# Another issue order for the eight units of a first attention layer

## The chip, the cores and the metric

One core of one Trainium2 chip runs the whole program. The metric is the device time of one execution in microseconds (us), as a median over executions. Five engines work beside each other and each executes its own instructions strictly in the order written: TensorE (PE), VectorE (DVE), ScalarE (ACT), GpSimd (POOL) and SyncE (SP, which issues transfers here). They meet only at semaphores.

## The reference, cut to what matters

The program is a gated network of four blocks, each an attention layer and a mixture of experts, on 8 sequences of 256 tokens with 256 features. The change lies in the attention of the first block alone:

```python
x = x + tanh(g_xattn[0]) * xattn(layernorm(x), ctx)
def xattn(n, ctx):                  # per sequence, one head of width 256, 1/16 = 1/sqrt(256)
    A  = softmax(causal((n@Wq) @ (n@Wk).T / 16)) @ (n@Wv)
    h  = LN(A + n)                  # with gamma and beta
    cA = softmax((h@Wcq) @ (ctx@Wck).T / 16) @ (ctx@Wcv)
    h2 = LN(cA + h)
    return relu(LN(relu(h2@W1 + b1) + h2))
```

The excerpt leaves out shapes and the epsilons. After this layer comes the first mixture of experts, then three more pairs of layers.

## The kernel before

`single_phase` (L2117) computes this layer. One unit k, of NK = 8, is one sequence: NT = 2 tiles of 128 tokens. There are NU = 4 sets of buffers, so unit k uses set u = k % 4 in round i = k // 4.

A unit is a chain of 17 products, the list `PRODUCTS` (L2131). nT, cT, pT, hT, cpT and h2T are "turns": four transposes on PE. The other eleven are twelve matmuls each, because every operand is held as a high and a low part (`mm3`, L91). After a product in `SPLIT`, ACT copies the result from PSUM as the high part (L2351) and DVE subtracts to get the low part (L2412; L2410 for QT and cQT); then PE may use it. S and cS are scores: DVE takes the extreme (L2420, L2425), ACT the exponential with its sum (L2357). A and cA are divided by that sum and added to the residual on DVE (L2437), and F gets its bias, its relu and its residual there (L2443, L2446).

Four steps of a unit are a layer norm: "n" (of x), the one after A, the one after cA, and "tail" after F. Each begins on DVE (L2367, L2370, L2372), goes to POOL for the power -0.5 (L2464) and back to DVE for the bias (L2379; L2394 for n); DVE waits there, and everything behind it on DVE waits too. ACT then scales the rows (L2333 for n, L2339 for the others). Behind A and cA, POOL multiplies by gamma and adds beta (L2472, L2474): these scaled steps are named "A*" and "cA*", and the turns hT and h2T need them. Behind the tail, "tail*" is the same two operations, then relu times the gate (L2481) and the sum into x (L2483).

The order of all this is set by numbers. `when(k, name)` is the place of the name in `PRODUCTS` plus 17/4 = 4.25 places for every unit; "n" stands at the place of cA plus 0.5 minus 17, the tail 1.5 places into the next round. PE and DVE follow `ORDER`, the steps sorted by `when`. ACT and POOL follow `SCALED`, which also has the starred steps, each 0.4 places behind its own step. On POOL a step n, A, cA or tail is its power, and a starred step is its two or four operations. PSUM has two banks for each set, so a product also waits until the one two places before it in its unit has been read (`before`, L2256 and after, the `used` counts).

In the middle of the phase one period of this order, with the starred steps, is

```
tail1 hT3 cA*2 cKT4 n6 tail*1 KT5 h2T2 cQT3 pT4 cT5 F2 cS3 A4 V5 A*4 nT6 cpT3 cV4 S5 QT6 cA3
```

where cA2 is the step just before tail1, and the next period begins with tail2. SP stores each turned context for a later layer and loads the next one; after the last store it writes zeros over `rows_x` (L2228) for the mixture of experts.

Of the kernel before, what the change touches and what calls it, by code (L numbers as in the profile page):

```python
# [26 lines left out]
S = 256  # L27
# [2076 lines left out]
def attention_layer(nc, G, I, layer, w=None):  # L2104
    if layer == 0:
        single_phase(nc, G, I, "att0", {n: I["L0_xattn_" + n] for n in ("Wq", "Wk", "Wv", "Wcq", "Wck", "Wcv", "W1")},
                     (I["L0_xattn_gamma"], I["L0_xattn_beta"], I["L0_xattn_b1"]))
    if layer == 1:
        small_phase(nc, G, I, "att1", 1, head_sources(I, 1), w, I["mask1"], (I["L1_bq"], I["L1_bk"], I["L1_bv"]), True)
    if layer == 2:  # L2110
        small_phase(nc, G, I, "att2", 2, head_sources(I, 2), w, I["mask2"], (I["L2_xattn_bq"], I["L2_xattn_bk"], I["L2_xattn_bv"]), False)
    if layer == 3:
        heads_phase(nc, G, I, "att3", 3, head_sources(I, 3), w,
                    (I["L3_xattn_ln_gamma"], I["L3_xattn_ln_beta"]), I["L3_xattn_gate"])


def single_phase(nc, G, I, name, weights, rows):  # L2117
# [8 lines left out]
    NU, NT = 4, 2  # L2126
# [1 line left out]
    scale = -1.0 / 16.0  # L2128
    W = {"Wq": 0, "Wk": 1, "Wv": 2, "Wcq": 3, "Wck": 4, "Wcv": 5, "W1": 6}

    PRODUCTS = ["nT", "QT", "KT", "cT", "V", "S", "cKT", "pT", "A", "cV", "hT", "cQT", "cS", "cpT", "cA", "h2T", "F"]  # L2131
    NP = len(PRODUCTS)
    at = PRODUCTS.index
    SPLIT = [p for p in PRODUCTS if p not in ("S", "A", "cS", "cA", "F")]
    NK = T // NT
    PER_UNIT = NT // TB
    when = lambda k, name: k * NP / NU + {"n": at("cA") + 0.5 - NP, "tail": NP + at("QT") + 0.5}.get(name, at(name) if name in PRODUCTS else 0)
    scaled_at = lambda k, name: when(k, name) + 0.4
    ORDER = sorted(((when(k, name), k, name) for k in range(NK) for name in ["n", "tail", *PRODUCTS]), key=lambda s: s[:2])
    SCALED = sorted(ORDER + [(scaled_at(k, name), k, name + "*") for k in range(NK) for name in ("A", "cA", "tail")], key=lambda s: s[:2])  # L2140
    ROWS = {"hT": 1, "h2T": 2}

    with ExitStack() as ctx:
        A = Alloc(nc, ctx, name)
# [8 lines left out]
        xT, QT, KT, V, pT, cT = (hl_u(n) for n in ("xT", "QT", "KT", "V", "pT", "cT"))  # L2153
# [37 lines left out]
        with nc.Block() as block:  # L2191
# [41 lines left out]
            def _(pe):  # L2233
# [31 lines left out]
                for _, k, name in ORDER:  # L2265
                    u, i = k % NU, k // NU
                    if k == 0 and name in USES:
                        pe.wait_ge(w_lo, SPLIT_ORDER.index(USES[name]) + 1)
                    if name in PRODUCTS:
                        if name == "nT":  # L2270
# [246 lines left out]
```

## Time and profile before

| what | us |
|---|---|
| median of 3 runs (3142.7 to 3169.62) | 3147.03 |
| the profiled execution | 3147.17 |
| its span, first to last instruction | 3145.4 |
| the first attention layer in that span | 0 to 285.86 |
| the first instructions of the layer after it | 287.2 |

The layer is a ninth of the span. Its units overlap; a barrier of all engines ends it, so a microsecond more or less in it moves all that follows. In the rows below, a row of the timeline gives the start and the duration in us, the engine, the line, the operation and its tiles (set numbers left out), how many instructions were merged, and in brackets how long the engine had been idle and what released it.

### The profile page before, as it was taken

What the parts mean: (1) busy time and instruction counts of PE and PEld (TensorE: products, weight loads), DVE (VectorE), ACT (ScalarE), POOL (GpSimd) and SP (SyncE); (2) the same over time, 40 slices, a digit from 0 to 9 for tenths busy, and PEclk for the clock granted to TensorE, in tenths of its full rate; (3) what the DMA queues carried; (4) which work ended last, traced back from release to release, by engine and by line L of the source; (5) the groups of instructions that cost most, each with busy time, mean ns of one, the idle gap of its engine ahead of it and who ended that gap; (6) DMA issues with size and microseconds to landing.
All of it is one profiled execution on the core that took longest, in us unless ns stands there. A gap on an engine that the chain in (4) does not pass through costs nothing. (4 is left out here: it accounts for less than half of the span.)

```text
span 3145.4 us, 56454 instructions
## 1 busy us (share of the span) xinstructions
PE 2594.7 (82%) x18271; PEld 2374.6 (75%) x18272; DVE 1532.9 (49%) x3601; ACT 1275.5 (41%) x3136; POOL 1314.2 (42%) x1261
## 2 busy tenths in 40 slices
PE   6774469379979999938997979999689998899992
PEld 6763468179978888828997867888578988789982
DVE  4663545566635344445553233433478776343332
ACT  3442135044533333304553433444367665433330
POOL 1445461664320847041001646540446664266313
PEclk8885689599979999969997889999899999799996
DMA  3031254300010434120000634330511110033312
GB/s 106 24 121 47 79 166 137 103 21 15 15 32 23 134 103 142 33 76 22 15 15 28 236 108 120 110 96 26 191 41 41 55 41 17 25 118 118 113 45 89
DMA packets 136994, 239.85 MB, mean 76 GB/s; under 512 B 17664, under 2 KB 85532, under 8 KB 134544
## 3 DMA queue, kind: packets, MB, share of 16 engines
q1 hardware_dynamic: 62320, 133.82, 13.7%
q10 hardware_dynamic: 60576, 64.88, 6.2%
q0 software_dynamic: 13824, 37.53, 3.9%
q8 instruction: 167, 2.74, 0.4%
q14 instruction: 107, 0.88, 0.1%
HBM read 162.35 MB, written 73.79 MB: 75 GB/s over the span
## 5 line engine op out<-in xcount | busy, mean ns | idle before, releaser
L564 ACT ACTIVATE moe_act<-moe_gu 128x256 f32<-128x256 f32 (+1 forms) x431 | 189.4, 439 | 610.6 <-PE moe_gu L95 610.4
L323 POOL TENSOR_TENSOR moe_wlo<-moe_raw,moe_whi 128x768 fp32r<-128x768 f32 (+1 forms) x170 | 342.1, 2012 | 36.6 <-issue 12.9
L847 DVE TENSOR_TENSOR moe_h<-moe_act,moe_gu 128x256 f32<-128x256 f32 x321 | 134.9, 420 | 370.0 <-ACT moe_act L564 361.4
L352 POOL DMA_INDIRECT moe_whi<-rows_y,moe_slot_r x144 | 138.6, 962 | 416.4 <-DMA rows_y<-moe_y 373.7
L93 PE MATMUL moe_yp<-moe_whi,moe_hThi 128*128 (+1 forms) x926 | 291.1, 314 | 8.4 <-DVE moe_hTlo L863 8.2
L93 PE MATMUL moe_gu<-moe_whi,moe_xThi 128*128 (+2 forms) x706 | 281.0, 398 | 0.0
L95 PE MATMUL moe_gu<-moe_whi,moe_xTlo 128*128 (+2 forms) x706 | 265.6, 376 | 0.0
L94 PE MATMUL moe_gu<-moe_wlo,moe_xThi 128*128 (+2 forms) x706 | 265.4, 376 | 0.0
L94 PE MATMUL moe_yp<-moe_wlo,moe_hThi 128*128 (+1 forms) x926 | 261.3, 282 | 0.0
L321 POOL CAST moe_whi<-moe_raw 128x768 fp32r<-128x768 f32 (+1 forms) x170 | 152.5, 897 | 259.3 <-DMA moe_raw<-in_moe_w 258.8
L95 PE MATMUL moe_yp<-moe_whi,moe_hTlo 128*128 (+1 forms) x926 | 260.6, 281 | 0.0
L863 DVE TENSOR_TENSOR moe_hTlo<-moe_tp,moe_hThi 128x256 fp32r<-128x256 f32 (+1 forms) x275 | 145.3, 528 | 233.0 <-ACT moe_hThi L570 232.0
L1845 ACT ACTIVATE att_p<-att_t 128x384 f32<-128x384 f32 (+1 forms) x256 | 139.3, 544 | 247.9 <-PE att_t L1739 127.1
L1763 PE MATMUL att_o<-att_vp,att_p 128*128 128x17 f32 x1792 | 233.9, 261 | 0.0
L1763 PEld LDWEIGHTS att_o<-att_vp,att_p 128*128 128x128 f32 x1792 | 229.8, 198 | 0.1
L1508 POOL TENSOR_TENSOR att_p<-att_p,att_ri 128x512 f32<-128x512 f32 x128 | 148.9, 1166 | 160.5 <-DVE att_ri L1409 159.2
L336 POOL DMA_INDIRECT rows_x<-moe_n_all,moe_slot_w x112 | 109.8, 981 | 225.3 <-DVEq L824 192.1
L570 ACT ACTIVATE moe_hThi<-moe_tp 128x256 fp32r<-128x256 f32 (+1 forms) x353 | 157.9, 447 | 97.6 <-PE moe_tp L417 49.9
L93 PEld LDWEIGHTS moe_yp<-moe_whi,moe_hThi 128*128 128x128 f32 x926 | 175.7, 190 | 11.5 <-DVE moe_hTlo L863 8.9
L94 PEld LDWEIGHTS moe_yp<-moe_wlo,moe_hThi 128*128 128x128 f32 x926 | 176.7, 191 | 0.0
L95 PEld LDWEIGHTS moe_yp<-moe_whi,moe_hTlo 128*128 128x128 f32 x926 | 175.3, 189 | 0.0
L95 PEld LDWEIGHTS moe_gu<-moe_whi,moe_xTlo 128*128 128x128 f32 x706 | 135.5, 192 | 24.9
(486 smaller groups left out, 8101.0 us busy)
## 6 DMA issues: line engine op xcount, KB each, us to landing
moe_raw<-in_moe_w SPq DMA_DIRECT2D x118, 384.0 KB, 3.2
moe_raw<-in_moe_w SPq DMA_DIRECT2D x52, 512.0 KB, 4.3
moe_xr<-rows_x ACTq DMA_DIRECT2D x69, 256.0 KB, 2.8
rows_y<-moe_y ACTq DMA_DIRECT2D x69, 256.0 KB, 2.1
rows_x<-att_zeros SPq DMA_DIRECT2D x16, 512.0 KB, 6.0
kd<-moe_wlo ACTq DMA_DIRECT2D x32, 256.0 KB, 3.7
vd<-moe_wlo ACTq DMA_DIRECT2D x32, 256.0 KB, 4.0
w_wk_hi<-kd SPq DMA_DIRECT2D x8, 1024.0 KB, 4.8
```

Of the source, the lines that this page charges most:

```text
L93: pe.matmul(out, lhs[0], rhs[0], start=first, stop=False, **kw)
L94: pe.matmul(out, lhs[0], rhs[1], start=False, stop=False, **kw)
L95: return pe.matmul(out, lhs[1], rhs[0], start=False, stop=last, **kw)
L321: pool.tensor_copy(hi_, cols)
L323: pool.tensor_tensor(lo_, cols, hi_.bitcast(F32), ALU.subtract).then_inc(w_done, 1)
L352: pool.indirect_dma_start(out=gath[t % NGA][:, k, :], out_offset=None, in_=rows_y[0:ROWS, :], in_offset=bass.IndirectOffsetOnAxis(ap=slot_ ...
L564: act.activation(act_sb[i % 2][:, :], gu[i % 2][:, 0:HC], func).then_inc(act_done, 1)
L570: act.activation(hT[0][i % 2][:, :, :], tp[i % 2][:, 0:CG * P].rearrange("p (c n) -> p c n", c=CG), ACT.Relu if biases else ACT.Copy).then ...
L863: v.tensor_tensor(hT[1][i % 2][:, :, :], src, hi_, ALU.subtract).then_inc(hT_lo, 1)
L1508: pool.tensor_tensor(p_sb[s % 4][:, :, :], p_sb[s % 4][:, :, :], ri[:, s % 4, :].rearrange("p (t o) -> p t o", o=1).broadcast_to([P, TB, S ...
L1763: mm = pe.matmul(out[:, t, g, :], p[:, at:at + P], v[:, c, h, :], start=(not rotary and g == 0 and i == 0), stop=(i == len(blocks) - 1), s ...
L1845: act.activation(p_sb[s % 3][:, :], t_ps[s % 2][:, 0:QB], ACT.Exp).then_inc(e_done, 1)
```

## The change

It sorts the same steps into another order. No operation, no tile and no transfer is added or taken away.

```diff
-    PRODUCTS = ["nT", "QT", "KT", "cT", "V", "S", "cKT", "pT", "A", "cV", "hT", "cQT", "cS", "cpT", "cA", "h2T", "F"]
+    PRODUCTS = ["nT", "QT", "KT", "V", "S", "cT", "pT", "A", "cKT", "cV", "hT", "cQT", "cS", "cpT", "cA", "h2T", "F"]
...
-    when = lambda k, name: k * NP / NU + {"n": at("cA") + 0.5 - NP, "tail": NP + at("QT") + 0.5}.get(name, at(name) if name in PRODUCTS else 0)
+    PLACE = {p: float(i) for i, p in enumerate(PRODUCTS)}
+    PLACE.update(cpT=13.3, cA=14.3, h2T=16.0, F=16.6)
+    when = lambda k, name: k * NP / NU + {"n": PLACE["cA"] + 0.5 - NP, "tail": NP + PLACE["QT"] + 0.5, **PLACE}[name]
```

In a unit, the turn of the context (cT) now stands behind the scores S, and its keys (cKT) behind A. The turn cpT and the product cA come 0.3 places later, h2T 1.0 and F 0.6 places later; n, which hangs on the place of cA, comes 0.3 later too. One period of the new order, by the same formulas, with the starred steps where POOL and ACT have them:

```
tail1 hT3 cA2 pT4 tail*1 cA*2 KT5 n6 cQT3 A4 V5 A*4 h2T2 cS3 cKT4 F2 S5 nT6 cV4 cpT3 cT5 QT6
```

The numbers that sort the middle of it are 22.75 for tail1, 22.80 for cA2, 23.15 for tail\*1, 23.20 for cA\*2 and 23.30 for n6; before they were 22.75, 22.50, 23.15, 22.90 and 23.00. The order is the same in every period; the last units have no successors, so n, nT, QT, KT and so on are missing from the last periods.

## Rows read from the trace of the kernel before

**Rows 1.** Busy time in a stretch of about one period.

```profile
core 0: us, PE busy (x) PEld busy (x) DVE busy (x) ACT busy (x) POOL busy (x), PEclk, DMA share, GB/s
105.00:133.50 28.50, 21.77 (x161) 20.99 (x160) 18.33 (x51) 12.41 (x28) 13.77 (x12) 0.88 0.05 19
```

**Rows 2.** Who waited for whom, 0 to 245: us, times, longest.

```profile
PE att_ps L2237 <- POOL att_h L2474: 34.0, 6, 6.1
```

**Rows 3.** Timeline of PE: two pairs of matmuls, and the turn h2T of unit 1.

```profile
44.19 0.41 PE L94 MATMUL att_ps<-att_V_lo,att_pT_hi 128*128 128x256 f32 x1
44.40 0.41 PE L95 MATMUL att_ps<-att_V_hi,att_pT_lo 128*128 128x256 f32 x1
...
49.99 0.28 PE L95 MATMUL att_ps<-att_w_hi,att_cT_lo 128*128 128x256 f32 x1
50.11 0.28 PE L93 MATMUL att_ps<-att_w_hi,att_cT_hi 128*128 128x256 f32 x1
...
111.69 1.09 PE L2237 MATMUL att_ps<-g_ident,att_h 128*128 128x128 f32 x4 [5.73 <-POOL att_h L2474]
```

**Rows 4.** Timeline of DVE in one period: F, A, V, nT, QT, cA, tail and n.

```profile
119.26 0.69 DVE L2443 TENSOR_TENSOR att_a<-att_ps,att_b 128x512 f32<-128x512 f32 x1
...
120.81 0.69 DVE L2425 TENSOR_REDUCE att_nm<-att_ps 128x2 f32<-128x512 f32 x1
122.14 0.87 DVE L2437 SCALAR_TENSOR_TENSOR att_a<-att_ps,att_ri,att_n 128x256 f32<-128x256 f32 x2 [0.64 <-PE att_ps L95]
...
125.34 0.68 DVE L2412 TENSOR_TENSOR att_V_lo<-att_ps,att_V_hi 128x512 fp32r<-128x512 f32 x1
127.06 0.69 DVE L2412 TENSOR_TENSOR att_xT_lo<-att_ps,att_xT_hi 128x512 fp32r<-128x512 f32 x1 [1.04 <-ACT att_xT_hi L2351]
...
131.34 0.69 DVE L2410 SCALAR_TENSOR_TENSOR att_QT_lo<-att_ps,att_QT_hi 128x512 fp32r<-128x512 f32 x1 [1.64 <-ACT att_QT_hi L2351]
...
137.24 1.21 DVE L2379 SCALAR_TENSOR_TENSOR att_nb<-att_mv,att_rstd 128x2 f32<-128x2 f32 x1 [0.81 <-POOL att_rstd L2464]
...
141.69 0.16 DVE L2394 SCALAR_TENSOR_TENSOR att_n_nb<-att_n_mv,att_n_rstd 128x2 f32<-128x2 f32 x1 [0.82 <-POOL att_n_rstd L2464]
```

**Rows 5.** Timeline of ACT: n, then tail\*, then the next copy.

```profile
113.60 1.09 ACT L2333 ACTIVATE att_n<-g_x,att_n_nb,att_n_rstd 128x256 f32<-128x256 f32 x2 [5.09 <-DVE att_n_nb L2394]
114.60 1.08 ACT L2339 ACTIVATE att_a<-att_a,att_nb,att_rstd 128x256 f32<-128x256 f32 x2
115.58 0.57 ACT L2351 ACTIVATE att_KT_hi<-att_ps 128x512 fp32r<-128x512 f32 x1
```

**Rows 6.** Timeline of POOL: tail\* from first to last operation, a power, cA\*, n's power.

```profile
115.75 1.27 POOL L2472 TENSOR_TENSOR att_a<-att_a,att_gamma 128x512 f32<-128x512 f32 x1 [2.39 <-ACT att_a L2339]
...
120.80 1.29 POOL L2483 TENSOR_TENSOR g_x<-g_x,att_a 128x512 f32<-128x512 f32 x1
...
136.51 0.69 POOL L2464 TENSOR_TENSOR att_rstd<-att_tmp,att_minus_half 128x2 f32<-128x2 f32 x1 [1.50 <-DVE att_tmp L2372]
137.17 1.26 POOL L2472 TENSOR_TENSOR att_a<-att_a,att_gamma 128x512 f32<-128x512 f32 x1
138.58 1.27 POOL L2474 TENSOR_TENSOR att_h<-att_a,att_beta 128x512 f32<-128x512 f32 x1
140.96 0.70 POOL L2464 TENSOR_TENSOR att_n_rstd<-att_n_tmp,att_minus_half 128x2 f32<-128x2 f32 x1 [1.11 <-DVE att_n_tmp L2372]
```

**Rows 7.** Starts of the tails of units 0, 3 and 7 on DVE.

```profile
106.82 0.74 DVE L2367 BATCH_NORM_STATS2 att_bn<-att_a 128x6 f32<-128x256 f32 x2
...
191.67 0.74 DVE L2367 BATCH_NORM_STATS2 att_bn<-att_a 128x6 f32<-128x256 f32 x2
...
276.11 0.75 DVE L2367 BATCH_NORM_STATS2 att_bn<-att_a 128x6 f32<-128x256 f32 x2
```

**Rows 8.** The last operation of the layer, on POOL, and SP's zeros.

```profile
284.60 1.26 POOL L2483 TENSOR_TENSOR g_x<-g_x,att_a 128x512 f32<-128x512 f32 x1
...
206.19 21.82 SPq L2228 DMA_DIRECT2D rows_x<-att_zeros  x16
```

## The prediction, before the changed kernel was run

> **What bounds the kernel now.** I read the stretches of busy time first, then the waits, then the timeline of one period engine by engine, and last the starts of the tails, which mark the periods. In 28.5 us, about one period, no engine is full: PE 21.8, DVE 18.3, POOL 13.8, ACT 12.4 us busy [rows 1]. So the layer is bound by waits between engines that each keep their order. The list of waits shows the great one on PE: six times the turn h2T waits for the rows that POOL writes, 34.0 us together [rows 2], 5.73 us in the period shown [rows 3]. After it PE runs at the lower of its clocks (1.2 GHz) for a few us: there matmuls start 0.21 us apart, at 2.4 GHz 0.12 us [rows 3]. The tails of units 0 and 3 start at 106.82 and 191.67 on DVE [rows 7], so a period is 84.85 / 3 = 28.28 us. The layer ends at 284.60 + 1.26 = 285.86 us [rows 8].
>
> **What the change removes.** The wait at h2T has a chain behind it: cA on PE, the norm on DVE, POOL's power, ACT's scaling, POOL's gamma and beta. Before, three steps of PE (hT, cKT, KT) stand between cA and h2T, two products of twelve matmuls (12 x 0.12 = 1.4 us each) and a turn. Now there are pT, KT, cQT, A and V: four products and a turn, some 3 us more cover. That is a real gain for PE. It can show only if the chain is no longer than before.
>
> **What it adds: a place in POOL's queue.** The starred steps follow at 0.4 places. Before, cA\*2 (22.90) stood ahead of n6 (23.00), and tail\*1 (23.15) behind both. Now tail\*1 (23.15) is ahead of cA\*2 (23.20), and n6 (23.30) is behind both. POOL works in order. Its tail\* takes 120.80 + 1.29 - 115.75 = 6.34 us, and cA\* 138.58 + 1.27 - 137.17 = 2.68 us [rows 6]. So h2T's rows come 6.3 us later than their own chain would allow, and the power of the next n, on which DVE waits with everything behind it, comes 9.0 us later. Before, that power was waited for only 0.82 us [rows 4]. Behind n on DVE stand cQT's low part, A with its norm, V, h2T and cS; behind n on ACT the copy of cQT. So the long chain of the period now runs through n on POOL, and I follow it around once, from the end X of one n's power to the next. Durations are those of the old rows; steps without a row are named.
>
> - To A on DVE: bias, ACT's n (its next instruction 1.0 us after it starts), ACT's copy of cQT (0.57) and its low part: X + 2.45 us [rows 4, 5].
> - A until V's low part is 125.34 - 122.14 = 3.20 us. Then h2T's low part waits, as nT's did, for ACT, which is busy with A\*: 127.06 - 125.34 = 1.72 us. With 0.6 for itself: X + 7.97 [rows 4].
> - cS 0.69, then 1.64 until the next low part (cKT) is released by ACT, which does the exponential first, then 0.6 for that: X + 10.9. The same wait of 1.64 stands before QT's low part now [rows 4].
> - F 120.81 - 119.26 = 1.55 [rows 4], S some 0.7: X + 13.15. Then ACT's exponential and the copy of nT, 1.64 again, and 0.69 for its low part: X + 15.5.
> - PE's QT 1.7, ACT's copy 0.6, the low part 0.6: X + 18.5, and the next tail starts.
> - The tail is a norm without the division: 3.2 - 0.97 = 2.2 us; hT's low part 0.6; cA until its power has ended 3.1: X + 24.4.
> - POOL's tail\* 6.3, cA\* 2.7, the power 0.8 with its start: X + 34.2 us.
>
> This period is 34.2 us against 28.28. All else fits beside it: DVE is then ready for n's bias at about X + 29.4 and stands for 4.8 us, PE's h2T comes at X + 33.4, and DVE's busy time of 18.3 is not near the limit.
>
> One thing of the trace works against cA as well, but is covered. The tail's bias takes 1.21 us where the same kind takes 0.16, because POOL's gamma starts at 137.17, just before the bias at 137.24 [rows 4, 6]. After the change it is cA's bias that meets a gamma; 1.05 us later on DVE costs nothing, since cA\* waits for tail\* anyway. (The Trainium skill, SBUF — State Buffer, "Who interferes with whom" and the list ahead of it, calls the port that DVE and POOL share an exclusive lock, held for the whole instruction; the row agrees, and by that rule too the sum stays as it is.)
>
> **The three parts of the layer.** I carried these durations through the new order by hand.
>
> Fill, to the tail of unit 0. The first V needed KT's low part by its bank; now it needs only QT's, and n1 stands behind KT0. So S0 starts about 24.5. This is mostly given back: V0's copy is then behind n1 on ACT, and QT1, QT2, QT3, QT4 start about 32, 50, 72 and 99 us, as before within 2 us. The tail follows QT at once in the new order, where cA's norm stood between. I get it at 102.1 against 106.82 [rows 7]: -4.7 us, between -8 and 0, since this is the longest stretch worked.
>
> Three periods, from the tail of unit 0 to that of unit 3: in each n5, n6 or n7 stands behind a tail\*. 3 x 34.2 = 102.6 against 84.85 us [rows 7]: +17.8, between +8 (if half the loss were met by slack) and +28 (if PE's low clock reaches into QT).
>
> Drain, from the tail of unit 3: before 285.86 - 191.67 = 94.2 us [rows 7, 8]. No n is left, so after cA\* it is the power of A that waits on POOL, until 15.7 us after the tail instead of 11.3; the rest of that period is then 12.4 us, in all 28.1. The next two have no V or S any more: 25.7 and 23.0. In the last pair cA7 stands behind tail6 on DVE, and h2T7 behind tail\*6 on POOL, with nothing left to cover either: 22.3 from tail to tail. From the last tail to the end 285.86 - 276.11 = 9.75, unchanged [rows 7, 8]. The sum is 108.8, so +14.6 us, between +5 and +20.
>
> Sum: -4.7 + 17.8 + 14.6 = +27.7 us. The profiled execution took 3147.17 us, 1.8 us beside its span, and lies on the median of 3147.03. Everything behind the layer's barrier moves with it: 3147.2 + 27.7 = 3174.9, I say **3175 us**.
>
> **Moved at no cost.** SP's queue: the stores and loads of the context come a few us later, a period before their use. After the last store SP issues the zeros, from 206.19 for 21.8 us now [rows 8]; the last cT is then turned near 232, so they are issued until some 256 and must land before the layer's end near 313. If that cover of over 50 us were gone, each us would count. No bank is reused sooner than it was read: cT now needs V's, cKT needs pT's bank read, both steps long done in the order.
>
> **Rivals.**
>
> The gain for PE decides. If h2T's rows came in time in the new order, the stall of 5.7 us and the low clock behind it (about 2 us) would go from each of some five periods: 5 x 7.7 = 38, to 3147 - 38 = 3109 us. It speaks for this that this wait is the only long one on PE [rows 2, 3]. Against it stands POOL: it would need tail\* to be done before cA's rows are scaled, thus a tail some 6 us ahead of cA, and the two are neighbours on DVE. It decides where the centre of cA comes later than tail's by over 6.3 us. 8%.
>
> It cancels. The better fill and a drain no longer than before meet the loss, when half of POOL's 9 us falls into time in which DVE would wait in any case: 17.8 / 2 - 8 to 17.8 - 4.7 less some drain, near 3152 us. 14%.
>
> The low clock stays. PE now stops twice in a period, before A (for pT's low part, after cA's norm) and at h2T. If it stays at 1.2 GHz between, the products from cS to QT take 2.6 to 2.9 us each instead of 1.4 to 1.7, and QT ends 4 us later: 3 x 4.2 + 2 x 3 = +19 on my sum, 3194 us. For it: the turn behind the stall runs at the low clock, its four transposes taking 1.09 us [rows 3]; against it: the granted clock of the old period is 0.88 in spite of its stall [rows 1]. (The Trainium skill, TensorE: Matmul & The Clock Gate, Part 1, says that "the default state is throttled, and activity releases the throttle"; by it more stops give more time at the lower clock.) 18%.
>
> That the change doesn't reorder POOL at all can't be: its queue is written from the same sorted list.
>
> **How the numbers follow.** My sum, 60%, spreads over 3160 to 3190. With 8% at 3109, 14% at 3152 and 18% at 3194, the range that leaves out no more than 2 in 10 is 3146 to 3200: it drops the fast case and the ends of the others. About 1%, 31 us, is what a measurement of this kernel tells from no change. Slower by over 1% (above 3178.5) are the low clock and four tenths of my sum: 0.42. Faster by over 1%: 0.08. Within 1%: 0.50.
>
> **What would show it.** In the changed profile: tails of units 0 to 3 some 34 us apart; on POOL four operations of tail\* right before cA\*'s two and n's power right after; on DVE n's bias idle some 5 us for that power; PE's h2T waiting for POOL as long as before or longer; 22 us between the last two tails. I am wrong if the tails come under 28 us apart, if DVE's wait for n's power stays under 1 us, or if the first tail starts after 107 us.

## The result and the profile after

The changed kernel takes 3189.59 us (median of 4 runs, 3165.32 to 3198.91) against 3146.89 us for the kernel before (4 runs): ratio 1.0118, 95% interval 1.0079 to 1.0156. It was run again unaltered, 12 runs beside 29 of the kernel before: 3182.34 against 3153.20 us, ratio 1.0079 (1.0049 to 1.0109). So it is slower, by 37 us by the first ratio and 25 us by the second, and the forecast of +27.7 us (a ratio of 1.0088) lies in both intervals. A ratio of 1.01 lies in both too, so it stays open whether the change costs more or less than 1%. Executions of one kernel differ by some 30 us; the two profiled ones of the changed kernel differ by 10.4 us (3165.32 and 3175.68), and only 2.3 of these lie in the layer. So what the change itself did is read from the layer, in the first of them, whose span is 3163.5 us.

The timeline of DVE after, as in [rows 4, 7], with the tails of units 0, 1, 2, 3 and 7:

```profile
100.07 0.74 DVE L2369 BATCH_NORM_STATS2 att_bn<-att_a 128x6 f32<-128x256 f32 x2
...
134.02 0.74 DVE L2369 BATCH_NORM_STATS2 att_bn<-att_a 128x6 f32<-128x256 f32 x2
...
139.91 1.21 DVE L2381 SCALAR_TENSOR_TENSOR att_nb<-att_mv,att_rstd 128x2 f32<-128x2 f32 x1 [0.81 <-POOL att_rstd L2466]
...
144.52 0.21 DVE L2374 TENSOR_SCALAR att_n_tmp<-att_n_mv 128x2 f32<-128x2 f32 x1
149.45 0.16 DVE L2396 SCALAR_TENSOR_TENSOR att_n_nb<-att_n_mv,att_n_rstd 128x2 f32<-128x2 f32 x1 [4.72 <-POOL att_n_rstd L2466]
151.25 0.69 DVE L2412 SCALAR_TENSOR_TENSOR att_QT_lo<-att_ps,att_QT_hi 128x512 fp32r<-128x512 f32 x1 [1.64 <-ACT att_QT_hi L2353]
...
155.01 0.68 DVE L2414 TENSOR_TENSOR att_V_lo<-att_ps,att_V_hi 128x512 fp32r<-128x512 f32 x1
156.74 0.69 DVE L2414 TENSOR_TENSOR att_xT_lo<-att_ps,att_xT_hi 128x512 fp32r<-128x512 f32 x1 [1.04 <-ACT att_xT_hi L2353]
...
159.60 0.69 DVE L2414 TENSOR_TENSOR att_KT_lo<-att_ps,att_KT_hi 128x512 fp32r<-128x512 f32 x1 [1.58 <-ACT att_KT_hi L2353]
...
164.22 0.69 DVE L2414 TENSOR_TENSOR att_xT_lo<-att_ps,att_xT_hi 128x512 fp32r<-128x512 f32 x1 [1.64 <-ACT att_xT_hi L2353]
...
167.94 0.74 DVE L2369 BATCH_NORM_STATS2 att_bn<-att_a 128x6 f32<-128x256 f32 x2
...
201.87 0.74 DVE L2369 BATCH_NORM_STATS2 att_bn<-att_a 128x6 f32<-128x256 f32 x2
...
292.44 0.69 DVE L2414 TENSOR_TENSOR att_xT_lo<-att_ps,att_xT_hi 128x512 fp32r<-128x512 f32 x1 [9.49 <-ACT att_xT_hi L2353]
...
297.71 0.75 DVE L2369 BATCH_NORM_STATS2 att_bn<-att_a 128x6 f32<-128x256 f32 x2
```

The tails of units 0 to 3 are (201.87 - 100.07) / 3 = 33.93 us apart, before 28.28 [rows 7]. n's bias, which stood 0.82 us for its power [rows 4], stands 4.72. POOL after, in answer to [rows 6, 8]: cA's power, the four operations of tail\*, the two of cA\*, n's power, and the layer's last operation:

```profile
139.19 0.70 POOL L2466 TENSOR_TENSOR att_rstd<-att_tmp,att_minus_half 128x2 f32<-128x2 f32 x1 [3.07 <-DVE att_tmp L2374]
139.85 1.27 POOL L2474 TENSOR_TENSOR att_a<-att_a,att_gamma 128x512 f32<-128x512 f32 x1
141.25 1.28 POOL L2476 TENSOR_TENSOR att_a<-att_a,att_beta 128x512 f32<-128x512 f32 x1
142.71 2.01 POOL L2483 TENSOR_SCALAR att_a<-att_a,g_tanh_g 128x512 f32<-128x512 f32 x1 [0.17 <-issue]
144.86 1.26 POOL L2485 TENSOR_TENSOR g_x<-g_x,att_a 128x512 f32<-128x512 f32 x1
146.08 1.26 POOL L2474 TENSOR_TENSOR att_a<-att_a,att_gamma 128x512 f32<-128x512 f32 x1
147.48 1.26 POOL L2476 TENSOR_TENSOR att_h<-att_a,att_beta 128x512 f32<-128x512 f32 x1
148.70 0.72 POOL L2466 TENSOR_TENSOR att_n_rstd<-att_n_tmp,att_minus_half 128x2 f32<-128x2 f32 x1
...
306.21 1.26 POOL L2485 TENSOR_TENSOR g_x<-g_x,att_a 128x512 f32<-128x512 f32 x1
```

From cA's power to n's power POOL never stands still for longer than 0.2 us. DVE has n's variance ready at 144.52 + 0.21, and POOL takes it up at 148.70. The layer ends at 306.21 + 1.26 = 307.47 us, 21.6 us later than before [rows 8]. SP's zeros start 25 us later [rows 8], in the view of SP's queue:

```profile
231.41 21.39 SPq L2230 DMA_DIRECT2D rows_x<-att_zeros  x16
```

They are issued until 252.8 us, and from 262 on the DMA engines are idle (a share of 0.00 in 262 to 290), 45 us ahead of the layer's end, so the zeros cost nothing. PE after, in answer to [rows 3]: its three long stops in a period, and the turn h2T of unit 7.

```profile
141.84 0.39 PE L93 MATMUL att_ps<-att_V_hi,att_pT_hi 128*128 128x256 f32 x1 [3.18 <-DVE att_pT_lo L2414]
...
148.89 1.09 PE L2239 MATMUL att_ps<-g_ident,att_h 128*128 128x128 f32 x4 [3.91 <-POOL att_h L2476]
152.00 0.58 PE L93 MATMUL att_ps<-att_KT_hi,att_QT_hi 128*128 128x256 f32 x1 [2.02 <-DVE att_QT_lo L2412]
...
290.69 1.08 PE L2239 MATMUL att_ps<-g_ident,att_h 128*128 128x128 f32 x4 [12.08 <-POOL att_h L2476]
```

And the waits after, 0 to 245 us as in [rows 2], and the busy time of one period as in [rows 1]:

```profile
PE att_ps L2239 <- POOL att_h L2476: 15.3, 6, 4.1
```

```profile
core 0: us, PE busy (x) PEld busy (x) DVE busy (x) ACT busy (x) POOL busy (x), PEclk, DMA share, GB/s
134.00:168.00 34.00, 23.03 (x159) 21.31 (x158) 18.42 (x51) 12.52 (x28) 13.60 (x12) 0.85 0.05 17
```

PE's wait at h2T, the greatest of the kernel before, is down from 34.0 us to 15.3 [rows 2], and the period is 5.65 us longer all the same. DVE is busy for 18.42 us of it, as it was for 18.33 before; what grew is its idle time. The waits of DVE in the period sum to 9.2 us before (0.81 for tail's power, 0.81 for cA's, 0.82 for n's, 2.62, 0.64, 0.83, 1.04, 1.65) and to 14.6 us after (0.82, 0.81, 0.98, 4.72, 1.64, 0.80, 1.04, 1.58, 1.64, 0.57).

### The profile page after: what moved, and what is told of

Read it like the earlier page. It is cut to its first block and busy times, and to the rows that moved or that the text cites. A ratio compares the mean times of both kernels' runs of the same rounds, so it can differ in the third digit from the quotient of the medians.

```text
span 3163.5 us, 56455 instructions
## 1 busy us (share of the span) xinstructions
PE 2603.6 (82%) x18272; PEld 2381.0 (75%) x18272; DVE 1532.6 (48%) x3601; ACT 1274.1 (40%) x3136; POOL 1315.2 (42%) x1261
## 3 DMA queue, kind: packets, MB, share of 16 engines
q1 hardware_dynamic: 62320, 133.82, 13.6%
```

## The experiments

Each is an edit of the changed kernel, but where another is named. "First tail", period and layer end are read as above: the first tail on DVE, a third of the way to the fourth, and the end of POOL's last operation of the layer, all in one profiled execution. n's wait is that of its bias for the power. The ratio is to the kernel before, in interleaved runs.

| kernel | first tail | period | layer end | n's wait | ratio (95% interval) |
|---|---|---|---|---|---|
| before | 106.82 | 28.28 | 285.86 | 0.82 | |
| changed | 100.07 | 33.93 | 307.47 | 4.72 | 1.0118 (1.0079 to 1.0156) |
| changed, again | 101.78 | 33.96 | 309.74 | 4.75 | 1.0079 (1.0049 to 1.0109) |
| tail\* far behind | 102.30 | 31.01 | 290.48 | 0.82 | 1.0004 (0.9977 to 1.0032) |
| tail\* ahead of A\* | 100.87 | 30.72 | 283.67 | 0.82 | 1.0003 (0.9972 to 1.0034) |
| before, tail\* ahead of n | 107.20 | 34.26 | 333.32 | 6.02 | 1.0180 (1.0119 to 1.0242) |
| tail\* shortened | 103.41 | 31.78 | 293.56 | 2.10 | 1.0059 (1.0030 to 1.0088) |
| tail\* just behind n | 103.21 | 33.74 | 303.07 | 0.82 | 1.0051 (1.0022 to 1.0080) |
| n ahead of both | 102.84 | 34.27 | 311.56 | 0.81 | 1.0065 (1.0040 to 1.0091) |
| cA\* ahead of tail\* | 104.76 | 35.39 | 311.09 | 5.67 | 1.0068 (1.0036 to 1.0100) |
| list alone | 107.43 | 31.70 | 297.13 | 0.82 | 1.0036 (1.0004 to 1.0069) |
| n parted | 97.19 | 27.02 | 267.85 | 0.82 | 0.9967 (0.9937 to 0.9996) |

**The theory** is the prediction's: n's power stands behind 9 us of POOL's queue, and the period goes round through it. **The rivals** are that PE's stops, with their low clock, set the period, and that it is the new order's own chain, whatever POOL does.

**The changed kernel again**, unaltered, for the scatter:

> The changed kernel once more, unaltered. The profile of it showed the layer end at 307.5 us against 285.9, a difference of 21.6 us, while the medians differ by 42.7 us. If all that the change does lies in the layer, the layer ends again within 1 us of 307.5 and the ratio to the kernel before comes out near 1.007 (21.6 of 3147), with single executions some 15 us apart for reasons outside the layer. If the change also costs something behind the layer's barrier, the ratio stays near 1.012 and the time from the barrier to the end is 10 to 20 us longer than before.

The period and the wait repeat within 0.03 us. The layer ends 2.3 us later, where 1 us was expected at most; 1.7 us of that stand before the first tail. From the layer's end to the span's end it is 2864.2 us, 8 more than in the first profile, so the 10 to 20 us of the other case are not seen.

**tail\* far behind.** The two operations of cA\* and n's power stay, and tail\* goes behind them and behind A\*:

```diff
-    scaled_at = lambda k, name: when(k, name) + 0.4
+    STAR = {"A": 0.4, "cA": 0.4, "tail": 2.1}
+    scaled_at = lambda k, name: when(k, name) + STAR[name]
```

> The changed kernel with tail* 2.1 places behind its tail in place of 0.4, so that on POOL it stands behind the next A* and no longer ahead of cA* and n's power. Theory (POOL's queue is the cost): DVE's wait for n's power falls from 4.7 us to under 1.5, the tails of units 0 to 3 come 29 to 30 us apart in place of 33.9, the layer ends near 283 us (280 to 290), and the total is about 24 us under the changed kernel. Rival (the new order itself, with PE at its low clock between two stops, is the cost): the period stays at 33 or more, the layer ends above 302.

n's wait is gone, 2.9 us of the period and 17 us of the layer with it. A place in the queue, with no work changed, gives back most of the layer's 21.6 us and half of the 5.65 us of the period. (ACT follows the same list, so its scaling of the tail's rows moves as well, here and in each edit of STAR.) But the period stays 2.7 us over the old one: 29 to 30 us was expected, and 31.01 is a miss.

**tail\* ahead of A\***, the same edit with 1.6, to have tail\* done sooner:

> The changed kernel with tail* 1.6 places behind its tail: on POOL behind the next A's power and ahead of A*, on ACT in the time in which it waits for A's norm. With tail* 2.1 places behind, n's power waited only 0.82 us, but the period was still 31.0 us, above the 28.28 of the kernel before. Theory (that placing has two prices of its own, ACT's scaling of tail* on the way to cKT's copy, 2.55 in place of 1.58 us, and F's second step on DVE, 1.42 in place of 0.69 us while POOL runs its beta): both go, the period is 29.0 to 29.6, the layer ends between 280 and 287. Rival (the new order's chain through DVE is that long in itself): the period stays at 30.7 or more.

DVE in a period of this kernel: the biases of n and A, and the two low parts that wait long for ACT.

```profile
142.46 0.16 DVE L2397 SCALAR_TENSOR_TENSOR att_n_nb<-att_n_mv,att_n_rstd 128x2 f32<-128x2 f32 x1 [0.82 <-POOL att_n_rstd L2467]
144.26 0.69 DVE L2413 SCALAR_TENSOR_TENSOR att_QT_lo<-att_ps,att_QT_hi 128x512 fp32r<-128x512 f32 x1 [1.64 <-ACT att_QT_hi L2354]
147.94 1.24 DVE L2382 SCALAR_TENSOR_TENSOR att_nb<-att_mv,att_rstd 128x2 f32<-128x2 f32 x1 [0.81 <-POOL att_rstd L2467]
...
153.69 0.69 DVE L2415 TENSOR_TENSOR att_KT_lo<-att_ps,att_KT_hi 128x512 fp32r<-128x512 f32 x1 [1.58 <-ACT att_KT_hi L2354]
```

Again the queue is clear and the period 30.72 us, 2.4 us over the old one, where 29.0 to 29.6 was expected: a miss, and the value named for the last rival. The two prices of the edit before are gone (cKT's copy 1.58 us again, F's second step 0.69), but A's bias now takes 1.24 us beside POOL's gamma of tail\*, much as the tail's did in the old order. No wait of DVE for POOL is longer than 0.83 us, yet its waits sum to 11.05 us against 9.2 before. Those for ACT are 7.5 of them against 5.3: cQT's copy behind the rows of n (1.64), cKT's copy behind the exponential of cS (1.58) and nT's copy behind the exponential of S (1.64), with three of 0.6 to 1.0, where the old order had one of 2.62, one of 1.65 and one of 1.04. The layer ends 2.2 us before that of the kernel before: the fill and the drain win what the periods lose.

**The old order with tail\* ahead of cA\* and n**, an edit of the kernel before, whose STAR is as above with 0.1 for the tail: the queue of the changed kernel alone, with nothing of its order on PE and DVE.

> The kernel before with tail* 0.1 places behind its tail in place of 0.4, so that on POOL it stands ahead of cA* and n's power; every other engine but ACT keeps its order. Theory: n's power and h2T's rows come 6 to 7 us later, the period of 28.3 becomes 34 to 35.5, and the drain loses about as much for each of four units; the layer ends at 320 to 335 us, the total is about 3185. Rival (the order on PE and DVE is the cost): the period stays under 30, the layer ends under 295.

```profile
154.63 0.16 DVE L2395 SCALAR_TENSOR_TENSOR att_n_nb<-att_n_mv,att_n_rstd 128x2 f32<-128x2 f32 x1 [6.02 <-POOL att_n_rstd L2465]
```

DVE stands 6.02 us for n's power, and the period is 34.26 us: the queue alone makes the old order's period as long as the new one's, and its layer ends 26 us later still. ACT's order moves here too, but DVE's long wait is for POOL.

**tail\* shortened**: relu and gate are left out of it, 2.01 us of 6.3.

```diff
-                            pool.tensor_scalar(a, a, 0.0, tg, ALU.max, ALU.mult)
-                            pool.drain()
```

> The changed order, but tail* loses one of its four operations on POOL, the relu times the gate (the computation lacks that relu and gate). It took 2.01 us and 2.15 us to the start of the next. If POOL's queue ahead of n's power is what the period goes round through, each us taken from tail* comes off each period: period 33.93 - 2.15 = 31.8 us, DVE's wait for n's power 4.72 - 2.15 to 4.72 (it may stay, as the whole ring shrinks), the layer's end near 292.5 in place of 307.5, total about 15 us less. If the period is set elsewhere (PE's stops, the copies on ACT), it stays at 33.5 or more and the layer ends behind 303.

```profile
145.68 0.69 DVE L2374 TENSOR_SCALAR att_n_tmp<-att_n_mv 128x2 f32<-128x2 f32 x1
148.46 0.16 DVE L2396 SCALAR_TENSOR_TENSOR att_n_nb<-att_n_mv,att_n_rstd 128x2 f32<-128x2 f32 x1 [2.10 <-POOL att_n_rstd L2466]
```

The period falls by 33.93 - 31.78 = 2.15 us, exactly what POOL no longer does between the two powers. Work taken away on POOL, which is busy for 13.6 of 34 us, comes off the period in full, with the order of no engine changed, ACT's neither: POOL's queue lies on the ring that sets it. The wait itself falls a little more, by 2.62, because the instruction ahead of it (0.69 in place of 0.21) now lies beside another operation of POOL.

**tail\* just behind n**, the STAR edit with 0.65:

> The changed order, with tail* alone moved behind n's power on POOL (0.65 of a place after its own step in place of 0.4), so that POOL has cA*, n's power, tail*, then A's power. If the 9 us of POOL hit whichever power DVE asks for next, n's power wait falls from 4.72 to about 0.8 us, A's power waits 3 to 4 us in its place, the period is about 33.2 us and the layer ends near 300. If it is n alone that must not wait, the period is near the 31.0 us of the kernel with tail* far behind, and the layer ends near 290.

DVE: the bias of n, cQT's low part and the bias of A.

```profile
147.60 0.16 DVE L2397 SCALAR_TENSOR_TENSOR att_n_nb<-att_n_mv,att_n_rstd 128x2 f32<-128x2 f32 x1 [0.82 <-POOL att_n_rstd L2467]
150.38 0.69 DVE L2413 SCALAR_TENSOR_TENSOR att_QT_lo<-att_ps,att_QT_hi 128x512 fp32r<-128x512 f32 x1 [2.62 <-ACT att_QT_hi L2354]
...
156.94 0.16 DVE L2382 SCALAR_TENSOR_TENSOR att_nb<-att_mv,att_rstd 128x2 f32<-128x2 f32 x1 [3.42 <-POOL att_rstd L2467]
```

n waits no longer, A does (3.42), and on ACT the rows of the tail now stand ahead of cQT's copy (2.62). The period is 33.74: the queue hits the next power that DVE asks for. (This profile is of one of the longest of ten executions, 3185.95 us, by what lies behind the layer; the ratio is that of all.)

**n ahead of both.** n itself goes a quarter of a place earlier, so that its power is ahead of tail\* and cA\*:

```diff
-    ... {"n": PLACE["cA"] + 0.5 - NP, ...
+    ... {"n": PLACE["cA"] + 0.25 - NP, ...
```

> The changed kernel with n 0.25 places earlier, so that on every engine n stands ahead of tail* and KT, while cA* stays behind tail*. The counterpart to putting cA* first: here h2T's rows still come late, n's power does not. Theory (what counts is the power that DVE waits for): DVE's wait for n's power falls under 1 us, the next power in POOL's queue, A's, then waits 2 to 3 us behind tail* and cA*; period 30 to 32, layer end 295 to 302. Rival (the rows of h2T set the period): the period stays at 33.5 or more.

```profile
145.97 0.16 DVE L2396 SCALAR_TENSOR_TENSOR att_n_nb<-att_n_mv,att_n_rstd 128x2 f32<-128x2 f32 x1 [0.81 <-POOL att_n_rstd L2466]
149.74 0.69 DVE L2414 TENSOR_TENSOR att_KT_lo<-att_ps,att_KT_hi 128x512 fp32r<-128x512 f32 x1 [3.61 <-ACT att_KT_hi L2353]
...
157.91 0.16 DVE L2381 SCALAR_TENSOR_TENSOR att_nb<-att_mv,att_rstd 128x2 f32<-128x2 f32 x1 [4.70 <-POOL att_rstd L2466]
```

A miss: the period is 34.27 us, no shorter. n is served at once, and A stands 4.70 us for its power behind the same 9 us of POOL; KT's copy waits 3.61 us on ACT behind the rows of n, tail and cA. So the loss is not n's in particular.

**cA\* ahead of tail\***, STAR with 0.3 for cA: the rows of h2T are done 4.8 us after the start of cA's power in place of 9.55, and n's power stays behind both.

> The changed kernel with cA* 0.3 places behind cA in place of 0.4: on POOL cA* then stands ahead of tail*, while n's power stays behind both. It parts the two things that wait. If n's power on DVE is what sets the period, as predicted, the period stays or grows a little (34 to 35.5, since cA* now waits for its own centre before tail* can begin), though h2T's rows come 6 us earlier and PE's wait for them vanishes; the last pair of tails comes 6 us closer, the layer ends between 300 and 310. If the rows of h2T set it, the period falls to about 28 and the layer ends under 290.

DVE's bias of n, and the stop of PE that follows, at cS:

```profile
157.05 0.16 DVE L2397 SCALAR_TENSOR_TENSOR att_n_nb<-att_n_mv,att_n_rstd 128x2 f32<-128x2 f32 x1 [5.67 <-POOL att_n_rstd L2467]
```

```profile
159.60 0.58 PE L93 MATMUL att_ps<-att_KT_hi,att_QT_hi 128*128 128x256 f32 x1 [7.58 <-DVE att_QT_lo L2413]
```

PE no longer stops at h2T; it stops 7.58 us later on, for cQT's low part, which stands behind n on DVE. The period is 35.39 us, the longest of all. The layer's end, 311.09 us, lies a little outside the 300 to 310 expected. So with h2T's wait gone, nothing is won: that wait is where PE's idle time comes to light and not its cause.

**The list alone**: the new `PRODUCTS`, without the later places of cpT, cA, h2T and F.

```diff
-    PLACE.update(cpT=13.3, cA=14.3, h2T=16.0, F=16.6)
```

> The reordered list of products alone, with every step at its whole-number place, so that cA stands ahead of the tail again and POOL has cA*, n, tail* as before. Theory (POOL's queue is the cost): no n's power waits over 1.5 us; A now follows cQT on DVE at once and its power may wait up to 2 us for tail*; period 28 to 30, layer end 278 to 292, total within 0.3% of the kernel before. Rival (the new place of cT, cKT, V and S is the cost, by whatever way): period above 32, layer end above 300.

DVE at A and F, and POOL beside it:

```profile
155.20 0.16 DVE L2380 SCALAR_TENSOR_TENSOR att_nb<-att_mv,att_rstd 128x2 f32<-128x2 f32 x1 [2.13 <-POOL att_rstd L2465]
...
156.66 1.73 DVE L2447 SCALAR_TENSOR_TENSOR att_a<-att_a,att_h 128x512 f32<-128x512 f32 x1
```

```profile
156.57 1.27 POOL L2473 TENSOR_TENSOR att_a<-att_a,att_gamma 128x512 f32<-128x512 f32 x1 [1.40 <-ACT att_a L2340]
```

Another miss: 31.70 us where less was expected. POOL has the old order here (cA\*, n, tail\*), but cT and cKT no longer stand ahead of A, so A comes sooner after the tail and its power waits 2.13 us behind tail\*. The first tail is at 107.43 us: what the changed kernel wins in the fill comes from the later places of cA, not from the list.

**n parted.** Built on what the others showed. For units 4 to 7, n moves to the gap in which DVE stood 1.64 us for the copy of nT, ACT scales its rows one place later (an "n\*" of its own), tail\* stands at 1.6, and cA of the last unit goes ahead of the tail before it:

```diff
-    when = ... {"n": PLACE["cA"] + 0.5 - NP, "tail": NP + PLACE["QT"] + 0.5, **PLACE}[name]
-    scaled_at = lambda k, name: when(k, name) + 0.4
+    when = ... {"n": PLACE["cA"] + 0.5 - NP if k < NU else -4.48, "tail": NP + PLACE["QT"] + 0.5, **PLACE, "cA": 14.3 if k < NK - 1 else 14.15}[name]
+    STAR = {"A": 0.4, "cA": 0.4, "tail": 1.6}
+    scaled_at = lambda k, name: when(k, name) + ((0.01 if k < NU else 1.03) if name == "n" else STAR[name])
...
-                    if name == "n":
+                    if name == "n*":
```

> A version meant to be the fastest: the changed order with tail* 1.6 places behind its tail, with n of the units 4 to 7 moved a period ahead into the time in which DVE waits for the exponential of S, its scaling on ACT set apart from its statistics and placed behind the copy of cT, and cA of the last unit ahead of tail6. Theory (the chain through DVE, ACT and POOL sets the period, PE has room): n's part of the chain, some 4 us from KT's low part to cQT's, goes; period 25.5 to 27, layer end 262 to 278, total 10 to 25 us under the kernel before. Rival (PE with its stops and its low clock sets the period): period 28 or more, no gain over the kernel before.

```profile
146.69 0.17 DVE L2375 TENSOR_SCALAR att_n_tmp<-att_n_mv 128x2 f32<-128x2 f32 x1
147.69 0.16 DVE L2397 SCALAR_TENSOR_TENSOR att_n_nb<-att_n_mv,att_n_rstd 128x2 f32<-128x2 f32 x1 [0.82 <-POOL att_n_rstd L2467]
147.76 0.69 DVE L2415 TENSOR_TENSOR att_xT_lo<-att_ps,att_xT_hi 128x512 fp32r<-128x512 f32 x1
```

nT's low part follows n without a wait, so n's norm fills what was idle. The period is 27.02 us and the layer ends at 267.85 us, 18 us ahead of the kernel before; the ratio 0.9967 (0.9937 to 0.9996) is below one. This version beats both kernels.

## Why the prediction was right

**The ring was right piece by piece.** With X the end of n's power, 148.70 + 0.72 = 149.42, the rows of DVE above, with the next 0.6 or 0.69 us for the low part itself, stand beside the forecast so: V's low part starts at X + 5.59 (forecast 2.45 + 3.20 = 5.65), h2T's is done at X + 8.0 (7.97), cKT's at X + 10.9 (10.9), the next tail starts at X + 18.5 (18.5, though 15.5 and the three steps behind it add up to 18.4). From there to n's next power it is 33.93 - 18.5 = 15.4 where 15.7 were forecast. Period: 33.93 for 34.2; DVE's wait for the power: 4.72 for 4.8; the bias of cA beside a gamma: 1.21, as forecast, at no cost since POOL is busy then anyway.

**That this ring is the cause** was shown in both directions: the queue put into the old order makes 34.26 us of 28.28; a queue 2.15 us shorter gives a period 2.15 us shorter; a queue cleared gives back 2.9 to 3.2 us of the 5.65.

**What the prediction did not part.** It counted the whole 5.65 us as one ring, and that ring is true while POOL is full. But it also holds some 2.4 us that stay with the queue cleared. Between X and X + 15.5 stand three waits of 1.6 us for ACT, which the forecast took as parts of the ring and did not hold against those of the old order, where all waits for ACT are 2.2 us less (5.3 against 7.5). So the rival in which PE's gain decides would not have come true with tail\* out of the way either. That it is these waits which hold the 2.4 us is argued from the list of DVE's waits, not shown: all its waits together grew by 1.8 us (11.05 against 9.2), and the other 0.6 us are time of its own instructions, some of them held up beside POOL. The kernel with n parted, which takes two of the three waits out, has a period 3.7 us shorter than that with tail\* at 1.6, but moves n as well.

**The sum by its terms**, for the layer of the profiled execution:

| term | forecast | measured |
|---|---|---|
| fill, to the first tail | -4.7 | 100.07 - 106.82 = -6.75 |
| three periods | +17.8 | 101.80 - 84.85 = +16.95 |
| drain, behind the tail of unit 3 | +14.6 | (307.47 - 201.87) - 94.2 = +11.4 |
| sum | +27.7 | +21.6 |

In the fill, seven profiles run the same order as far as the first tail (the changed kernel twice, and those with tail\* far behind, ahead of A\*, shortened and just behind n, and with cA\* ahead of tail\*). They have it at 100.07 to 104.76, on average at 102.34, 4.5 us ahead of before; the term was right within its scatter, and the first profile is the earliest of the seven. Its source is as told: the tail follows QT with no norm between. The drain was over-sized in one place: behind the tail of unit 3 the steps to the next were forecast 28.1, 25.7, 23.0 and 22.3 us, and are 26.58, 24.47, 23.16 and 21.63. The first two were taken 1.2 to 1.5 us too long each. The wait came as told (in the first, A's bias follows its power 15.4 us after the tail, 15.7 forecast, with DVE standing 2.08 us); the rest of that step takes 11.1 us where 12.4 were forecast. Which piece of the rest is shorter is not known. The last pair came as told: 21.63 us, before 11.87, with PE standing 12.08 us for the rows of h2T7 and DVE 9.49 us for its copy. That one pair holds 9.8 of the drain's 11.4 us, and in the kernel with n parted, where cA7 stands ahead of the tail, it is back at 258.10 - 246.21 = 11.9 us; with tail\* at 1.6 alone it is 273.92 - 256.80 = 17.1.

**The total was hit in part by luck.** In the layer the change cost 21.6 us, 6.1 less than forecast. The medians of the first comparison differ by 42.7 us, 15 more than forecast, and nothing in the forecast names a cost of the rest. In eleven of the twelve profiles of all kernels the time behind the layer is 2855.6 to 2864.2 us; in the twelfth, that of tail\* just behind n, it is 2881.1. So executions differ behind the layer by more than the forecast was off. Whether the change adds a few us there is not shown.

**One sign was misjudged.** PE's wait at h2T was to stay as long or grow. In the period it fell from 5.73 us [rows 3] to 3.91. The rest came out as stops before A (3.18) and before cS (2.02), the first of them named under the rival of the low clock, the second not at all. The time was not touched by that, because it was summed along DVE and POOL. (The two matmuls at the lower clock in [rows 3] lie behind PE's wait for pT at 43 us, not behind one at h2T; behind h2T at 111.69 they are also 0.21 us apart, so the reading holds.)

**The rivals.** "It cancels" would need half the loss to fall into time in which DVE waits in any case; the periods gave back 0.85 of 17.8 us. "The low clock stays" came true in part: the granted clock of the period is 0.85 against 0.88 [rows 1], and behind the stops at h2T and cS it is 0.50 (1.2 GHz) from 148 to 157 us, so that cS and cKT take 2.6 us each. It did not reach as far as that rival needs: from 157.5 to 167, with F, S, cV and QT, it is 1.00. PE in cS, then in QT:

```profile
152.38 0.41 PE L94 MATMUL att_ps<-att_KT_lo,att_QT_hi 128*128 128x256 f32 x1
152.59 0.41 PE L95 MATMUL att_ps<-att_KT_hi,att_QT_lo 128*128 128x256 f32 x1
...
165.30 0.28 PE L95 MATMUL att_ps<-att_xT_hi,att_w_lo 128*128 128x256 f32 x1
165.42 0.29 PE L93 MATMUL att_ps<-att_xT_hi,att_w_hi 128*128 128x256 f32 x1
```

They start 0.21 us apart in cS and 0.12 in QT. The slow cS and cKT didn't lengthen the ring: DVE takes the extreme of cS without a wait at 157.35, and QT came at the X forecast for the high clock. Behind the barrier the two profiles differ little: from the layer's end to the span's end it is 2859.5 us before (3145.4 - 285.86) and 2856.0 after (3163.5 - 307.47).

## What to carry to other kernels

In a hand-sorted pipeline, the places of the cheap steps decide as much as those of the products: list for each in-order engine what stands ahead of every short operation on which another engine waits, for 9 us of unhurried work ahead of a 0.7 us power cost 6.0 us a period in the old order, and in the new one some 3 of the 5.65 us that it lost. Do not go by the engine with the greatest single wait (PE at h2T here); go once around the ring that the waits close, with durations from rows, and look at what is next when the first wait is taken out. Where a norm must be asked for and waited for, put it where its engine stands idle anyway, and give the rows that hang on it a place of their own.

## What the runs showed of the hardware

Three instructions of DVE were held up beside an operation of POOL on two tensors. The bias of 0.16 us took 1.21 to 1.25, and ends with POOL's gamma (139.91 + 1.21 and 139.85 + 1.27, both 141.12); the residual of F took 1.73 in place of 0.69 (the list alone, beside the gamma shown there); and the addition of epsilon to the variance, with one input, took 0.69 in place of 0.17 (tail\* shortened). Not every instruction is: one of a norm's statistics kept its 0.75 us wholly beside such an operation (n ahead of both, at 216.56). POOL's operation with a scalar (relu times the gate) held up the addition of epsilon too, for 0.58 us (the list alone, at 152.49, ending with POOL's 151.04 + 2.01), but not the residual. In the kernel with tail\* far behind, POOL:

```profile
278.62 2.00 POOL L2484 TENSOR_SCALAR att_a<-att_a,g_tanh_g 128x512 f32<-128x512 f32 x1 [0.17 <-issue]
```

and DVE beside it:

```profile
279.23 0.69 DVE L2449 SCALAR_TENSOR_TENSOR att_a<-att_a,att_h 128x512 f32<-128x512 f32 x1
```

All of its 0.69 us lie beside POOL's. (The Trainium skill, SBUF — State Buffer, "Who interferes with whom", says that a DVE instruction with two inputs in SBUF contends with a GpSimd instruction that reads SBUF; the bias and the residual beside gamma agree with it, this row does not.)
